# A fused attention and MLP block: low halves of the probabilities turned by DMA transposes, high halves as f16 on TensorE

### What is the reference?

```python
# x: (4, 512, 256), c: (4, 1, 256)
mod = silu(c) @ W_mod + b_mod
sh_msa, sc_msa, g_msa, sh_mlp, sc_mlp, g_mlp = split(mod, 6)
# attention: qkv = x @ W_qkv; softmax(q k^T / 8) v per head; out @ W_out + b_out
x = x + g_msa * attention(layernorm(x) * (1 + sc_msa) + sh_msa)
x = x + g_mlp * (gelu((layernorm(x) * (1 + sc_mlp) + sh_mlp) @ W1 + b1) @ W2 + b2)
```

### What does the change do?

The scaling on GpSimd now writes f16 high halves (`probs_hi`) in place of scaled float32 values. VectorE makes the low halves before the transpose, from SBUF, as `probs * recip - probs_hi`. TensorE transposes the f16 high halves with an f16 identity, into PSUM in f16, and ScalarE copies a whole tile of two heads out at once. The low halves are transposed by a DMA per tile, 128 of them in all, issued by SyncE, and lie where the gates lie later. The products with the low halves are put apart from those with the high halves (`values_hi`, `values_lo`) and come later. The gate rows are made by one product with four rows, go to DRAM, and come back replicated to 128 partitions after the last transposes. Orders of the steps on ScalarE, VectorE, GpSimd and TensorE are changed too.

```diff
@@ buffers
+        ident_half = sb("ident_half", [P, P], F16)
...
-        silu_rep = r2_temp[:, 0:CC * B * P].rearrange("p (c b m) -> p c b m", c=CC, b=B)
-        bmod_rep = r2_temp[:, 2 * T:3 * T].rearrange("p (g d) -> p g d", g=2)
+        gate_rows = r2_temp[0:B, 0:T].rearrange("p (g d) -> p g d", g=2)
+        bmod_rows = r2_temp[0:B, 2 * T:3 * T].rearrange("p (g d) -> p g d", g=2)
...
+        probs_hi = sb("probs_hi", [P, 2, 2, T], F16)
+        probs_lo = gates[:, :, :, :].rearrange("p b g d -> p (b g d)").bitcast(F16).rearrange(
+            "p (t h k) -> p t h k", t=QT, h=2)
...
+        ps_half = ps_turn[:, :, :].rearrange("p b t -> p (b t)").bitcast(F16).rearrange("p (b h k q) -> p b h k q", b=2, h=2, k=KC)
@@ SyncE
+            sp.wait_ge(gates_read, 1)
+            sp.dma_start(gate_store, gate_rows.rearrange("b g d -> b (g d)")).then_inc(gates_stored, 16)
+            def turn_lo(p, qt):
+                sp.wait_ge(lo_made, QT * p + qt + 1)
+                if qt == 0 and p >= 2:
+                    sp.wait_ge(vals_made, p - 1)
+                sp.dma_start_transpose(probsT_lo[:, p % 2, :, :, qt * P:(qt + 1) * P].rearrange("p h k q -> p (h k) q"),
+                                       probs_lo[:, qt, :, :].rearrange("p h k -> p (h k)")).then_inc(lo_turned[qt], 16)
+            def replicate_gates(b):
+                sp.wait_ge(lo_turned[b], 16 * NP)
+                sp.dma_start(gates[:, b, :, :].rearrange("p g d -> p (g d)"),
+                             gate_store[b:b + 1, :].to_broadcast([P, 2 * D])).then_inc(gates_loaded[min(b, 1)], 16)
+            for p in range(NP):
+                for qt in range(QT):
+                    turn_lo(p, qt)
...
@@ GpSimd, scale(p, qt)
                 pool.wait_ge(recip_ready, s + 1)
-                nc.gpsimd.tensor_tensor(probs[:, qt, :, :], probs[:, qt, :, :],
+                if qt >= 2 or exists(p, back=1):
+                    pool.wait_ge(turned, s - 1)
+                    pool.wait_ge(lo_made, s - 1)
+                nc.gpsimd.tensor_tensor(probs_hi[:, qt % 2, :, :], probs[:, qt, :, :],
                                         recip[:, qt, :].unsqueeze(2).to_broadcast([P, 2, T]),
                                         ALU.mult).then_inc(probs_scaled, 1)
@@ ScalarE
             def exps(p, u, qt):
                 act.wait_ge(max_ready, QT * p + qt + 1)
+                if exists(p, back=1):
+                    act.wait_ge(lo_made, QT * (p - 1) + qt + 1)
...
-            def turn_hi(p, u, qt, h):
-                act.wait_ge(turned, 2 * (QT * p + qt) + h + 1)
-                nc.scalar.activation(probsT_hi[:, u, h, :, qt * P:(qt + 1) * P],
-                                     ps_turn[:, h, :].rearrange("p (k q) -> p k q", k=KC),
+            def turn_hi(p, u, qt):
+                act.wait_ge(turned, QT * p + qt + 1)
+                nc.scalar.activation(probsT_hi[:, u, :, :, qt * P:(qt + 1) * P], ps_half[:, qt % 2, :, :, :],
                                      ACT.Copy).then_inc(turn_hi_ready, 1)
@@ VectorE
-            def turn_lo(p, u, qt, h):
-                dve.wait_ge(turn_hi_ready, 2 * (QT * p + qt) + h + 1)
-                nc.vector.tensor_tensor(probsT_lo[:, u, h, :, qt * P:(qt + 1) * P],
-                                        ps_turn[:, h, :].rearrange("p (k q) -> p k q", k=KC),
-                                        probsT_hi[:, u, h, :, qt * P:(qt + 1) * P],
-                                        ALU.subtract).then_inc(turn_lo_ready, 1)
+            def lo_part(p, qt):
+                s = QT * p + qt
+                dve.wait_ge(probs_scaled, s + 1)
+                if exists(p, back=1):
+                    dve.wait_ge(lo_turned[qt], 16 * p)
+                for h in range(2):
+                    ins = nc.vector.scalar_tensor_tensor(out=probs_lo[:, qt, h, :], in0=probs[:, qt, h, :],
+                                                         scalar=recip[:, qt, h:h + 1], in1=probs_hi[:, qt % 2, h, :],
+                                                         op0=ALU.mult, op1=ALU.subtract)
+                ins.then_inc(lo_made, 1)
@@ TensorE
-                        ins = nc.tensor.matmul(gate_bank(b)[:, g * D:(g + 1) * D], silu_rep[:, c, b, :],
+                        ins = nc.tensor.matmul(ps_turn[0:B, 0, g * D:(g + 1) * D], silu_c[:, c, :],
                                                wmod_raw[:, c, k * D:(k + 1) * D], start=(c == 0), stop=(c == CC - 1))
...
-            def turn(p, qt, h):
+            def turn(p, qt):
...
-                for k in range(KC):
-                    ins = nc.tensor.transpose(ps_turn[:, h, k * P:(k + 1) * P], probs[:, qt, h, k * P:(k + 1) * P], ident[:, :])
+                for h in range(2):
+                    for k in range(KC):
+                        ins = nc.tensor.transpose(ps_half[:, qt % 2, h, k, :], probs_hi[:, qt % 2, h, k * P:(k + 1) * P],
+                                                  ident_half[:, :])
                 ins.then_inc(turned, 1)
...
+                if exists(j, back=2):
+                    for qt in range(QT):
+                        pe.wait_ge(lo_turned[qt], 16 * (j - 1))
+                    values_lo(0, u)
+                    values_lo(1, u)
```

More of the change, by code:

```diff
@@ L96, in dit_block_kernel @@
         newton = sb("newton", [P, NT], F32)
-        cond_sb = sb("cond_sb", [B, COND], F32)
         exp_c = sb("exp_c", [P, CC, B], F32)
@@ L134, in dit_block_kernel @@
         x_of = [a.rearrange("p (t d) -> p t d", t=QT) for a in (x_first, x_one, x_next[:, 0:QT * D], x_next[:, QT * D:])]
-        silu_rep = r2_temp[:, 0:CC * B * P].rearrange("p (c b m) -> p c b m", c=CC, b=B)
-        bmod_rep = r2_temp[:, 2 * T:3 * T].rearrange("p (g d) -> p g d", g=2)
+        gate_rows = r2_temp[0:B, 0:T].rearrange("p (g d) -> p g d", g=2)
+        bmod_rows = r2_temp[0:B, 2 * T:3 * T].rearrange("p (g d) -> p g d", g=2)
         bias_raw = r2_temp[:, 3 * T:4 * T].rearrange("p (g d) -> p g d", g=2)
         bias_hi = r2_temp[:, 4 * T:5 * T].bitcast(F16)[:, 0:2 * D].rearrange("p (g d) -> p g d", g=2)
+        cond_sb = r2_temp[0:B, 5 * T:5 * T + COND]
         h_hi = r2[:, 0, 0, :].rearrange("p (f t) -> p f t", f=FC)
@@ L192, in dit_block_kernel @@
         gates_read = sem("gates_read")
+        gates_stored = sem("gates_stored")
+        gates_loaded = [sem("gates_first_loaded"), sem("gates_loaded")]
         xn_ready = sem("xn_ready")
@@ L213, in dit_block_kernel @@
         turn_hi_ready = sem("turn_hi_ready")
-        turn_lo_ready = sem("turn_lo_ready")
+        lo_made = sem("lo_made")
+        lo_turned = [sem(f"lo_turned{qt}") for qt in range(QT)]
+        vals_first_made = sem("vals_first_made")
         vals_made = sem("vals_made")
@@ L220, in dit_block_kernel @@
         o_lo_ready = sem("o_lo_ready")
-        xr_loaded = sem("xr_loaded")
+        xr_loaded = [sem("xr_first_loaded"), sem("xr_loaded")]
         attn_made = sem("attn_made")
@@ L267, in over_batches @@
             body(B - 1, True, True)
-        def gate_bank(b):
-            return ps_turn[:, b, :] if b < 2 else ps_vals[:, :]
         block = ctx.enter_context(nc.Block())
@@ L280, in _ @@
             wqkv_dst = wqkv_raw.rearrange("p (c w) h m -> p c w (h m)", c=DC)
-            sp.dma_start(cond_sb[:, :], cond).then_inc(cond_loaded, 16)
+            gate_store = nc.dram_tensor("gate_store", (B, 2 * D), F32).ap()
+            sp.dma_start(cond_sb, cond).then_inc(cond_loaded, 16)
             sp.dma_start(x_of[0], x_tiles[:, 0, :, :]).then_inc(x_loaded[0], 16)
@@ L290, in _ @@
                 row = b_mod[k * D:(k + 1) * D].rearrange("(a n) -> a n", a=1)
-                sp.dma_start(bmod_rep[:, g, :], row.to_broadcast([P, D])).then_inc(small_loaded, 16)
+                sp.dma_start(bmod_rows[:, g, :], row.to_broadcast([B, D])).then_inc(small_loaded, 16)
             for g, b_row in ((0, b_out), (1, b2)):
@@ L303, in _ @@
                 sp.dma_start(b1_col[:, :], b1.rearrange("(k p) -> p k", p=P)).then_inc(b1_loaded, 16)
[L305 to L311, removed]
+            sp.wait_ge(gates_read, 1)
[13 more added lines that the diff above has]
+                    turn_lo(p, qt)
+                    if p == NP - 1 and qt == 1:
+                        sp.wait_ge(v_made, NP)
+                        sp.dma_start(x_res[:, 0, :, :], x_tiles[:, 0, :, :]).then_inc(xr_loaded[0], 16)
+                if p == 0:
+                    sp.wait_ge(gates_stored, 16)
+                if p == 1:
+                    sp.wait_ge(mod_made, 2)
+                    for b in range(2, B):
+                        sp.dma_start(x_of[b], x_tiles[:, b, :, :]).then_inc(x_loaded[b], 16)
+            replicate_gates(0)
+            sp.dma_start(x_res[:, 1:B, :, :], x_tiles[:, 1:B, :, :]).then_inc(xr_loaded[1], 16)
+            for b in range(1, B):
+                replicate_gates(b)
             def store(b, before, last):
@@ L331, in _ @@
                                     pattern=[[-1, P]], channel_multiplier=1).then_inc(consts_ready, 1)
```

(142 more changed lines are left out.)

### What did one profiled run look like?

The page is one execution under the profiler, slowest core; times in us unless marked ns, Lnnn a source line. Parts: engine busy times, 40 slices in busy tenths (PEclk is TensorE's granted clock), DMA queues, the critical chain, the costliest instruction groups (busy, mean ns, idle before and its releaser), DMA issues.

```text
span 646.8 us, 12771 instructions
## 1 busy us (share of the span) xinstructions
PE 602.4 (93%) x4450; PEld 367.5 (57%) x4450; DVE 486.5 (75%) x887; ACT 450.5 (70%) x1016; POOL 331.4 (51%) x231
## 2 busy tenths in 40 slices
PE   4997889898899999999999999999998989999986
PEld 3464445454455555555555555555555757686846
DVE  5488977999979778888888888888887356454642
ACT  3474788886788888887888887888877153525270
POOL 0233567876777887886566776567775200000000
PEclk9997999999999999999999999999999999999999
DMA  8810000000000000000000000000002100000001
GB/s 267 302 52 15 1 1 0 2 2 1 1 2 2 1 1 2 1 1 2 0 0 0 0 0 0 0 0 0 0 2 87 45 1 18 17 2 32 0 32 33
DMA packets 13781, 14.94 MB, mean 23 GB/s; under 512 B 2984, under 2 KB 12208, under 8 KB 13744
## 3 DMA queue, kind: packets, MB, share of 16 engines
q1 hardware_dynamic: 13744, 14.44, 6.8%
HBM read 12.34 MB, written 2.10 MB: 22 GB/s over the span
## 4 chain that ended last, share of the span: by engine, by line
PE 74%; DVE 13%; ACT 9%; issue 1%; POOL 1%; DMA 1%; SPq 0%; ACTq 0%
PE ps_turn L947 15%; PE ps_scores L931 11%; PE ps_vals L908 11%; PE ps_proj L840 6%; PE ps_proj L842 6%; PE ps_proj L841 6%; PE ps_scores L842 4%; PE ps_scores L840 4%; PE ps_scores L841 4%; DVE neg_max L661 3%; ACT r L430 3%; DVE r L672 3%; ACT r L437 2%; DVE r L637 1%; PE ps_vals L841 1%
## 5 line engine op out<-in xcount | busy, mean ns | idle before, releaser
L347 POOL TENSOR_TENSOR r<-r,recip 128x1024 f32<-128x1024 f32 x128 | 241.9, 1896 | 165.3 <-DVE recip L667 165.2
L672 DVE TENSOR_TENSOR r<-ps_turn,r 128x512 f16<-128x512 f32 x256 | 169.4, 682 | 46.9 <-ACT r L437 46.3
L430 ACT ACTIVATE r<-ps_scores,neg_max 128x512 f32<-128x512 f32 x256 | 175.6, 704 | 22.7 <-DVE neg_max L661 22.6
L437 ACT ACTIVATE r<-ps_turn 128x512 f16<-128x512 f32 x256 | 149.1, 603 | 52.7 <-PE ps_turn L947 51.2
L661 DVE TENSOR_REDUCE neg_max<-ps_scores 128x2 f32<-128x1024 f32 x128 | 155.5, 1216 | 15.5 <-PE ps_scores L931 15.3
L947 PE MATMUL ps_turn<-ident,r 128*128 128x128 f32 x1024 | 153.1, 280 | 8.3 <-DVE r L672 7.3
L947 PEld LDWEIGHTS ps_turn<-ident,r 128*128 128x128 f32 x1024 | 110.7, 141 | 73.8 <-issue 56.5
L931 PE MATMUL ps_scores<-r 64*128 64x512 f16 x768 | 100.8, 382 | 1.5 <-DVE r L637 1.5
L908 PE MATMUL ps_vals<-r,v_hi 128*64 128x512 f16 x512 | 78.3, 385 | 4.6 <-ACT r L406 4.6
L931 PEld LDWEIGHTS ps_scores<-r 64*128 64x128 f16 x768 | 29.9, 95 | 55.5 <-issue 33.0
L430 ACT ACTIVATION_READ_ACCUMULATOR r<-ps_scores,neg_max 128x1 f32 x256 | 56.7, 221 | 0.0
(11 more groups left out here) (126 smaller groups left out, 900.8 us busy)
## 6 DMA issues: line engine op xcount, KB each, us to landing
r<-in_L_cond_W_qkv_dram SPq DMA_DIRECT2D x2, 1152.0 KB, 10.3
r<-in_x_dram SPq DMA_DIRECT2D x4, 512.0 KB, 4.1
r<-in_L_cond_W_dram SPq DMA_DIRECT2D x2, 1024.0 KB, 13.9
wqkv<-in_x_dram SPq DMA_DIRECT2D x1, 2048.0 KB, 9.6
out_dram<-wqkv SPq DMA_DIRECT2D x8, 256.0 KB, 2.1
r<-in_L_cond_W_mod_dram SPq DMA_DIRECT2D x1, 1024.0 KB, 6.4
r<-in_L_cond_W_out_dram SPq DMA_DIRECT2D x1, 1024.0 KB, 13.8
r<-in_L_cond_W_qkv_dram SPq DMA_DIRECT2D x2, 384.0 KB, 5.3
```

The costliest lines, as they stand in the source:

```text
L347: nc.gpsimd.tensor_tensor(probs[:, qt, :, :], probs[:, qt, :, :], recip[:, qt, :].unsqueeze(2).to_broadcast([P, 2, T]), ALU.mult).then_inc ...
L430: e = nc.scalar.activation(probs[:, qt, h, :], ps_scores[qt % 2][:, h, :], ACT.Exp, bias=neg_max[:, qt % 2, h:h + 1], accum_out=sums[:, u, ...
L437: nc.scalar.activation(probsT_hi[:, u, h, :, qt * P:(qt + 1) * P], ps_turn[:, h, :].rearrange("p (k q) -> p k q", k=KC), ACT.Copy).then_in ...
L672: nc.vector.tensor_tensor(probsT_lo[:, u, h, :, qt * P:(qt + 1) * P], ps_turn[:, h, :].rearrange("p (k q) -> p k q", k=KC), probsT_hi[:, u ...
```

### How fast was the old version?

| | |
|---|---|
| time, median of 3 | 648.86 us |
| the profiled execution, its own time | 648.62 us |
| its span in the profile | 646.8 us |
| TensorE busy | 602.4 us (93%) |
| VectorE busy | 486.5 us (75%) |
| ScalarE busy | 450.5 us (70%) |
| GpSimd busy | 331.4 us (51%) |
| chain that ended last, by engine | PE 74%, DVE 13%, ACT 9% |
| mean granted clock of TensorE | 0.993 of full speed |

### What happened to the run time?

New time over old: 1.2075, so slower.

The changed kernel takes 782.29 us (779.79 to 788.58, four runs) against 648.57 us before, in runs made beside them. The ratio is 1.2075, with a 95% interval of 1.2001 to 1.2149: slower by a fifth.

What follows compares the result with a forecast made beforehand. TensorE was taken to limit the heads' loop, with VectorE close behind, at 12.4 us a step. 42 us gained there, 3 us for gate products and about 2 us of reload cost gave 649 - 43 = 606 us, range 582 to 690.

Steps and rivals of the forecast that it cites:

- the price of a low half: VectorE in the heads' loop: low halves keep two instructions a tile of about 0.68 us, perhaps a little less from SBUF.
- The price of the f16 transposes: TensorE in the heads' loop: 0.055 to 0.07 us each against 0.128 for float32; 32 a step save 1.9 to 2.3 us.
- the predicted 12.4: Heads' loop: us a step, as TensorE and VectorE, both near 11.8 us in fixed orders, don't fill perfectly.
- the sum behind 606 us: Whole kernel: 649 - 43 = 606 us, from the loop's gain, the gate products and the gates' reload.
- 42 were counted: Heads' loop: 32 steps, each 1.3 us shorter than 13.73 us, gain 42 us.
- The feared other side: DMA transposes, four a step: 3.1 us each would fit; at 4 us each, a 16 us step and about 720 us.
- the slower side: Whole kernel slower than before: chance 0.30, with the rate of the transposing DMAs as the strongest way there.
- the 2 us assumed for reloading the gates: End of the kernel: the gates' reload costs about 2 us.
- The 3 us of the gate products: Gate products: four in place of sixteen, counted at 3 us.

### Why was the prediction wrong?

It said 606 us, with 582 to 690 as the range; 782.3 us were measured, against 648.6 before.

**The main cause.** The low halves are now made on VectorE from two sources in SBUF, while GpSimd scales the next tile, which also reads SBUF. The two instructions exclude each other: one waits for the whole of the other. The low half rose from 682 to 1541 ns, VectorE from 129 to 149 busy us in 150, and a step of the loop from 13.73 to 18.46 us. Three runs of one execution each show it. Moving only that one source from PSUM to SBUF in the kernel before, with no DMA transpose and nothing else changed, took 767.7 us, with a low half of 1298 ns. Cutting GpSimd's scaling in the changed kernel to 16 of 512 columns took 594.4 us, with a low half of 779 ns. With the other 496 columns filled with zeros by GpSimd, which kept it 2.3 us at work on each tile but nearly only writing, the kernel took 639.7 us. So of the 188 us between 782.3 and 594.4, some 143 go with the reads of GpSimd's scaling. The other 45 go in part with the length of GpSimd's work and in part with reads that it still did, and were not separated. How they would come out with the real scaling and no exclusion was not measured either: the fill with its 16 columns is 2.30 us long, and the scaling alone was 1.90.

**The step that failed.** The prediction kept the price of a low half: "two instructions a tile of about 0.68 us", and "perhaps a little less from SBUF". It took over a duration measured with a source in PSUM, and looked at VectorE and GpSimd as two engines with room of their own. That GpSimd scales each tile for 1.90 us, 82 of 150 us in the loop, stood in the rows and the trace, but GpSimd has no term in the sum. What the runs showed in its place is 1541 ns for a low half. Even with the scaling cut its median is 742 ns, a little more than 0.68 us and not less. The Trainium skill says in "SBUF — State Buffer", section "Who interferes with whom", that a VectorE instruction with two SBUF inputs contends with a GpSimd instruction that reads SBUF, not with one that only writes it, because the second input comes through a shared read interface. This case agrees on both halves: about 3.0 us for two low halves beside a scaling that reads, 1.41 us for two beside a fill that only writes.

**What was right.** The price of the f16 transposes: sixteen in a row took 1.07 us, 0.067 each, where 0.055 to 0.07 was predicted. The 32 of a step took 2.31 us in three groups in place of 4.70 us in six, 2.4 us less against the 1.9 to 2.3 predicted. With GpSimd's scaling cut to 16 columns a step took 12.29 us, against the predicted 12.4, with TensorE and VectorE both near full (148.27 and 144.77 of 150 us). So the sum behind 606 us holds once GpSimd is nearly out of the way; that run leaves out most of the scaling, so it can't show that a kernel with all of its work would get there. The sum took 13.73 us for all 32 steps, though most of the earlier ones took over 15 us before the change. In the run of 594.4 us the last low half starts at 446.8 us in place of 505.1, 58 us sooner where 42 were counted, so the closeness to 606 is in part luck.

**The feared other side.** The prediction's way to a slower kernel was the rate of the DMA transposes: at 4 us each, a kernel of 720 us, which lay above the top of its own range. SyncE took 1.23 us to issue one and it landed after 3.0 us. In the kernel of 594.4 us four fitted into a step of 12.29 us; TensorE's weight loads waited for them 7.6 us in 300. Without 120 of the 128 the kernel still took 776.9 us. The 782.3 us lie on the slower side, which had a chance of 0.30, but beyond the 720 us and by another way than the one that the chance was given for.

**Small terms.** The part after the last low half takes 143.5 us in place of 141.7, which fits the 2 us assumed for reloading the gates, though other orders there changed too. The 3 us of the gate products were not isolated.

### What carries over to other kernels?

Before an operand moves from PSUM to SBUF, count the SBUF sources of the VectorE instruction that reads it, and look at what GpSimd does at that moment. If the instruction would then have two, and GpSimd is reading, add the two durations rather than overlap them. Orders that release a GpSimd instruction and start such a VectorE instruction at once, as a reciprocal did here, make them meet nearly every time. A DMA transpose of such tiles can be hidden; here the work that was to feed it was what cost.

### What did the runs show of the hardware that was not expected?

- The exclusion goes both ways and is by whole instructions. With the low half's source moved to SBUF in the kernel before, a subtraction that began 1.46 us before GpSimd's end was over 0.55 us after it, and one that began 1.82 us before such an end was over 0.55 us after it too. The profile's spans on GpSimd are rough, but these two agree. GpSimd's scaling took 1.89 us where it began first, and up to 2.47 us where a low half did; its mean went from 1896 to 2184 ns. GpSimd's cast of 512 columns behind it took 1.07 us in the changed kernel and 0.61 before.
- The profile shows this wait as a long instruction and not as a wait: the low halves of the changed kernel have a mean of 1541 ns and 0.0 us of idle time before them.
- An instruction with a source in PSUM was not held up. The old low half never took more than 693 ns, and VectorE's row maxima took 1211 ns in the changed kernel and 1216 before.
- A DMA transpose of a tile of 128 x 1024 f16 within SBUF took 1.23 us of SyncE's queue and 3.0 us to landing. With 120 of the 128 gone VectorE's low half stayed at 1523 ns, against 1541.
- TensorE's granted clock was below full in some stretches in which it had gaps. In the changed kernel its mean was 0.90 over 300 to 450 us, where TensorE was busy for 114.75 us of the 150, and 0.94 over 150 to 300, where it was busy for 102.15, so it ran at 1.2 GHz rather than 2.4 in part of both. It was 1.00 in the run of 594.4 us, where TensorE was busy for 148.27, but also in the kernel before with the source in SBUF, where it was busy for 122.47. So the sum of the gaps doesn't decide it. What the lower clock cost was not measured.
